# One PSUM eviction moved to VectorE, layer-norm sums moved to another bank and row, and the output projection issued one step earlier

## What was changed

The eviction of the second head of a pair goes from ScalarE to VectorE. In `ln_partA` for the next block, the sum of x goes to row 0 of `P[5]` and the sum of squares to row 64 of `P[4]`, and the first of them waits for the state update of the last pair and not for the eviction. `omk01` is called two steps behind `gapply`, and its waits are exchanged to fit the banks.

```diff
@@ ln_partA @@
+                        if stB_row:
+                            return e.matmul(stB[stB_row:stB_row + 1, :],
+                                            onesc_sb[:, 0:1],
+                                            scr16[:, sl:sl + 512],
+                                            start=(c == 0), stop=(c == 7),
+                                            tile_position=(0, stB_row),
+                                            skip_group_check=True)
                         return e.matmul(stB[0:1, :], onesc_sb[:, 0:1],
                                         scr16[:, sl:sl + 512],
                                         start=(c == 0), stop=(c == 7))
@@ ln_tail @@
                 m_var = p.do("vector", lambda e: e.scalar_tensor_tensor(
-                    st_f[0:1, 512:1024], sc_F[0:1, 0:512], -1.0, stB[0:1, :],
+                    st_f[0:1, 512:1024], sc_F[0:1, 0:512], -1.0,
+                    stB[stB_row:stB_row + 1, :],
                     ALU.mult, ALU.add), waits=[m_m2], mark=True)
@@ head pairs @@
-                    m_revB = p.do("scalar", lambda e, c=c: e.copy(
+                    m_revB = p.do("vector", lambda e, c=c: e.tensor_copy(
                         retj[64:128, 512 * c:512 * c + 512], P[5][64:128, :]),
                         waits=[m_ret_i[3], m_sq_prev[c % 2]], mark=True)
                     m_rev = m_revB
-                    m_retj_ev[c] = m_revB
+                    m_retj_ev[c] = Mark("m_vector", m_revB.value)
@@ layer norm of the next block @@
-                    ln1_ctx = ln_partA(m_x_next, P[4], P[5],
+                    ln1_ctx = ln_partA(m_x_next, P[5], P[4],
                                        xoff=4096 * ((j + 1) % 2),
                                        bufs=(ln1_f, ln1scr, ln1_b),
-                                       first_waits=[m_retj_ev[7]])
+                                       first_waits=[m_Mcast[7]],
+                                       stB_row=64)
@@ output projection @@
-                    if c >= 3:
-                        omk01(0, c - 3, extra=([prev_op[0], hoist_fin]
-                                               if c == 3 else []))
-                        omk01(1, c - 3,
-                              extra=([prev_op[1]] +
+                    if c >= 2:
+                        omk01(0, c - 2,
+                              extra=([prev_op[0]] +
                                      ([ln1_ctx[3]] if j + 1 < nj else [])
-                                     if c == 3 else []))
+                                     if c == 2 else []))
+                        omk01(1, c - 2, extra=([prev_op[1], hoist_fin]
+                                               if c == 2 else []))
...
-                    for k in (range(5, 8) if m < 2 else range(8)):
+                    for k in (range(6, 8) if m < 2 else range(8)):
```

More of the change, by code:

```diff
@@ L306, in build, with ln_partA @@
             m_x_next = load_x(1, []) if nj > 1 else None
-            def ln_partA(m_src, stA, stB, xoff=0, bufs=None, first_waits=()):
+            def ln_partA(m_src, stA, stB, xoff=0, bufs=None, first_waits=(),
+                         stB_row=0):
                 st_f, sc_F, st_b = bufs if bufs is not None else (stat_f, scrF, stat_b)
@@ L330, in ln_partA, with ln_tail @@
                     prev_mm[c % 2] = mm_stat
-                return ln_tail(stA, stB, xoff, (st_f, sc_F, st_b), mm_stat)
-            def ln_tail(stA, stB, xoff, bufs, mm_stat):
+                return ln_tail(stA, stB, xoff, (st_f, sc_F, st_b), mm_stat,
+                               stB_row=stB_row)
+            def ln_tail(stA, stB, xoff, bufs, mm_stat, stB_row=0):
                 st_f, sc_F, st_b = bufs
```

## What the kernel has to compute

```python
def block(x):                                     # x: 8 x 2048 x 1024
    x = x + attn(layernorm(x))
    return x + ffn(layernorm(x))

def attn(x):                                      # 16 heads of 64
    q, k, v = per-head products of x with wq, wk, wv
    scores = einsum('bsnd,btnd->bnst', q, k) * D  # D: gamma_n ** (s - t), causal
    ret = einsum('bnst,btnd->bsnd', scores, v)
    norm = (ret - mean) / sqrt(var + 1e-5) * gn_scale + gn_bias   # per head
    gate = x @ w1
    return (gate * sigmoid(gate) + norm) @ w2

def ffn(x):                                       # 8 experts, top 2, and a shared one
    return sum_e combine_e * (silu(x @ w1_e) @ w2_e) \
         + sigmoid(x @ sgw) * ((silu(gate) * up) @ shared_down)
```

## The kernel as it stood

| what | us |
|---|---|
| time, median of 2 runs (1909.41 to 1915.54) | 1912.47 |
| profiled execution, its own time | 1912.19 |
| span of the slowest core (the others from 1887.7) | 1910.7 |
| TensorE busy | 1528.1 |
| VectorE busy | 791.7 |
| ScalarE busy | 396.9 |
| from the start to 730 us (weights in, attention, router), span | 730 |
| the feed-forward stage behind it, span (TensorE busy 1080.53) | 1180.7 |

### One profiled run, no edit

The page is one execution under the profiler, slowest core; times in us unless marked ns, Lnnn a source line. Parts: engine busy times, 40 slices in busy tenths (PEclk is TensorE's granted clock), DMA queues, the critical chain, the costliest instruction groups (busy, mean ns, idle before and its releaser), DMA issues.

```text
span 1910.7 us, 20780 instructions; the slowest of 8 cores (1887.7 to 1910.7 us)
## 1 busy us (share of the span) xinstructions
PE 1528.1 (80%) x7156; PEld 614.5 (32%) x7156; DVE 791.7 (41%) x1502; ACT 396.9 (21%) x715; POOL 24.9 (1%) x34
## 2 busy tenths in 40 slices
PE   0665776767676557998999999999999999999950
PEld 0221221122121123443343444444444444443420
DVE  0376566567655643222233233333333333332333
ACT  2423332342342121110211111111211111111100
POOL 1000000000000000000000000000000000000000
PEclk9755765765585568999999999999999999999985
DMA  9000020020000054003203222032222202223025
GB/s 144 7 1 1 0 45 1 1 45 1 1 23 1 1 81 74 1 1 48 41 2 44 44 45 45 1 52 38 45 45 40 50 1 45 44 45 67 1 66 176
DMA packets 41351, 67.26 MB, mean 35 GB/s; under 512 B 3858, under 2 KB 16530, under 8 KB 41250
## 3 DMA queue, kind: packets, MB, share of 16 engines
q0 software_dynamic: 26432, 48.65, 16.2%
q1 hardware_dynamic: 14818, 17.29, 2.8%
HBM read 101.96 MB, written 12.58 MB: 60 GB/s over the span
## 4 chain that ended last, share of the span: by engine, by line
PE 63%; DMA 15%; DVE 8%; issue 4%; ACT 4%; DVEq 3%; ACTq 1%; POOL 0%; SPq 0%; POOLq 0%
PE P L1255 19%; PE P L1287 18%; DMA we_sb<-we 11%; PE P L666 3%; PE P L1120 3%; PE P L1173 3%; PE P L1131 3%; PE P L713 3%; PE P L916 3%; PE P L451 2%; DMA xj<-x 2%; DVE s_sb L697 2%; DMA x1rl<-x1s 2%; DVEq L883 1%; DVEq L97 1%
## 5 line engine op out<-in xcount | busy, mean ns | idle before, releaser
L1255 PE MATMUL P<-x2st,we_sb 128*128 128x512 bf16 x2048 | 453.9, 383 | 11.2 <-DMA we_sb<-we 11.2
L1287 PE MATMUL P<-htil,we_sb 128*128 128x512 bf16 x1984 | 437.9, 382 | 10.3 <-DMA we_sb<-we 10.2
L1266 ACT ACTIVATE hs_scr<-P 128x512 bf16<-128x512 f32 x256 | 152.9, 597 | 776.2 <-PE P L1255 773.9
L1255 PEld LDWEIGHTS P<-x2st,we_sb 128*128 128x128 bf16 x2048 | 199.2, 98 | 258.2 <-issue 27.6
L1299 DVE TENSOR_TENSOR acc<-acc,P 128x512 f32<-128x512 f32 x248 | 170.5, 688 | 259.4 <-PE P L1287 257.9
L1287 PEld LDWEIGHTS P<-htil,we_sb 128*128 128x128 bf16 x1984 | 194.8, 98 | 249.5 <-issue 19.8
L1273 DVE TENSOR_TENSOR htil<-hs_scr,bcomb 128x512 bf16<-128x512 bf16 x256 | 108.9, 425 | 355.8 <-ACT hs_scr L1266 355.8
L713 PE MATMUL P<-s_sb,vst 128*64 128x512 bf16 (+3 forms) x128 | 58.0, 453 | 49.0 <-DVE s_sb L697 49.0
L451 PE MATMUL P<-xlnj,w1a_sb 128*128 128x512 bf16 x256 | 66.8, 420 | 28.7 <-DVE xlnj L391 26.4
L690 DVE SCALAR_TENSOR_TENSOR s_sb<-P,gmn_sb,masks_sb 128x512 bf16<-128x512 f32 (+3 forms) x128 | 70.1, 548 | 36.8 <-PE P L672 36.8
L666 PE MATMUL P<-qt,kst 64*128 64x512 bf16 x128 | 73.6, 588 | 13.8 <-DVE ktok L598 6.7
(11 more groups left out here) (167 smaller groups left out, 1253.2 us busy)
## 6 DMA issues: line engine op xcount, KB each, us to landing
we_sb<-we POOLq DMA_DIRECT2D x16, 2048.0 KB, 14.5
out<-acc SPq DMA_DIRECT2D x4, 2048.0 KB, 8.7
xj<-x POOLq DMA_DIRECT2D x4, 1024.0 KB, 26.0
x1s<-xj SPq DMA_DIRECT2D x4, 1024.0 KB, 5.3
wgu_sb<-wgu POOLq DMA_DIRECT2D x1, 4096.0 KB, 32.0
x1rl<-x1s SPq DMA_DIRECT2D x4, 1024.0 KB, 10.9
w1a_sb<-w1a POOLq DMA_DIRECT2D x1, 2048.0 KB, 21.1
w2a_sb<-w2a POOLq DMA_DIRECT2D x1, 2048.0 KB, 34.1
```

The costliest lines, as they stand in the source:

```text
L1255: last = e.matmul(bank[:, :], we1_sb[:, 1024 * k + 128 * f:1024 * k + 128 * f + 128], x2st[:, ST * k + 512 * j:ST * k + 512 * j + 512], st ...
L1266: e.activation(hs_scr[:, hsl:hsl + 512], bank[:, :], AF.Silu),
L1287: last = e.matmul(bank[:, :], we2_sb[:, 1024 * f + 128 * m:1024 * f + 128 * m + 128], htil[:, pslot + 512 * f:pslot + 512 * f + 512], star ...
```

## Forecast, written ahead of the run

In the four attention blocks, some 620 of 1,910.7 us, TensorE was taken to wait on short ScalarE and VectorE chains. Terms 2.3 - 2.1 - 2.0 - 2.8 - 1.8 = -6.4 us from 1912.5 gave 1906, range 1897 to 1914.

## Timing with the edit

Run time stayed within half a per cent, down by 0.4%.

| | before | after |
|---|---|---|
| time, median (us) | 1914.5 (22 runs) | 1905.7 (23 runs) |
| lowest (us) | 1904.89 | 1898.83 |
| ratio, 95% interval | 1 | 0.996 (0.9949 to 0.9972) |
| span of the slowest core in the profiled execution (us) | 1910.7 | 1907.8 |

Some executions of either kernel, with a lower granted clock on one die or both, took up to 2129 us, so the ratio is taken over undisturbed runs alone, whose medians are 1911.7 (15 runs) and 1904.8 us (20 runs). 0.4% of 1914.5 us is 7.7 us (interval 5.4 to 9.8).

What follows compares the result with a forecast made beforehand.

Steps and rivals of the forecast that it cites:

- Block 3, where there is no state update: Head pairs of block 3: the shorter chain shows until the key eviction binds, 0.3 us a pair, 7 x 0.3 = -2.1 us.
- The copy: Head pairs, blocks 0 to 2: the eviction moved to VectorE delays its later evictions 0.38 us; net 0.11 a pair, +2.3 us.
- The last pair of each block: End of each attention block's head pairs: only the statistics follow, so they start sooner, 4 x 0.5 = -2.0 us.
- The layer-norm sums: Layer-norm statistics: sums in columns 0 and 64 should overlap, saving half of ScalarE's 5.7 us wait in three blocks, -2.8 us.
- One matmul fewer behind the last application: Output projection: three matmuls instead of four follow the last normalised block, 4 x 0.45 = -1.8 us.
- The rival: Attention blocks: whole 0.38 us delay survives in 21 pairs (+8.0), statistics don't overlap (0): +2.1, 1914.6 us; no separate chance given.

## Looking back

### Why the kernel became 0.4% faster, and which terms of the forecast held

The time fell from 1914.5 to 1905.7 us (medians; ratio 0.996, interval 0.9949 to 0.9972). The forecast was 1906 us, 6.4 us less than 1912.5, by five terms; the traces of the attention blocks (664 us, not the some 620 of the forecast) show 5.16 us less, means over the eight cores of one execution each. Of the five terms one held in size too, three had the right mechanism and were off by 0.8 to 1.2 us, and one failed. That the total came within 0.3 us of the median is in part luck: the failed term (2.2 us off) and the last pairs (0.8) gave less than forecast, and 1.2, 0.9 and 0.3 us the other way made up for most of it. The interval of the measured difference is itself 4.4 us wide.

**Main cause: two serial waits behind the head pairs became parallel.** The two evictions of a head pair (copies of its result out of PSUM) ran on ScalarE one behind the other, and the group-norm sums and everything queued on TensorE waited for both. On ScalarE and VectorE side by side they start within 0.02 us. And the two layer-norm sums, both into column 0 of the array, ran one after the other; with one sent to column 64 they overlap. With the eviction moved alone, the attention blocks took 661.85 us against 664.23 (2.4 us less); with the sums moved alone, 661.09 (3.1 us less), so the sums are the larger part. In the whole change the stretch between last eviction and first group-norm application fell by 4.23 us over three blocks, and block 3's head pairs by 2.99 us.

- **Block 3, where there is no state update, was to gain 0.3 us a pair, 2.1 in all.** Right mechanism, size too small: 2.99 us over seven intervals, 0.43 each, the same with the eviction moved alone. The forecast let the key eviction cut the gain. The trace shows why it didn't: before, the query eviction on VectorE sat idle 1.57 us for its product, and the copy of 0.69 us fitted into that; the key eviction ends at 610.84 us and the cross product behind it starts at 611.01.
- **The copy was to push VectorE back by 0.38 us in blocks 0 to 2, of which 0.11 a pair would survive, 2.3 us.** Right sign and mechanism, half the size: +1.13 us over 21 intervals, 0.05 each. VectorE was pushed back by more than forecast, 0.50 us (the state update starts 0.80 us after the first eviction and not 0.30), and yet less of it came through: the value eviction starts only 0.15 us later (3.23 us after the first eviction, against 3.08), and the products that TensorE makes behind it only 0.05 us later (286.57 - 282.78 = 3.79 us, against 289.31 - 285.57 = 3.74).
- **The last pair of each block was to gain 0.5 us, 2.0 in all.** In blocks 0 to 2, with the sums already overlapped, moving the eviction as well took 1.15 us off three blocks (52.64 to 51.49), 0.38 each. In block 3 nothing: 13.64 to 13.62 us, because there the square behind the two evictions started 0.51 to 0.55 us after the VectorE copy had ended, where in all other 31 pairs it was 0.14 us or less; why is open. So 1.2 and not 2.0.
- **The layer-norm sums were to overlap, 2.8 us.** Right. Moved alone they took 3.08 us off three blocks; with the sum of squares put back to row 0 and all else of the change kept, 3.59 us came back. The row alone does it, the swapped banks don't. The Trainium skill (TensorE: Matmul & The Clock Gate, "Packing small matmuls — row/col tiling") has matmuls at different tile positions run concurrently, the column following from where the output starts in PSUM. The trace agrees: 24 pairs with equal means of 587 ns, the two of the first pair of block 1 starting 0.01 us apart, and no idle time between the two.
- **One matmul fewer behind the last application was to save 0.45 us a block, 1.8 in all.** This step failed: the whole stretch behind the last application was 135.86 us against 135.44 before, and 134.79 with the whole change kept and only this part undone. The matmuls left there did take 1.44 us and not 1.87. But the next eight write to a bank that VectorE must first have read, and they started 1.67 us after the last application and not 1.80, in all 24 stretches of blocks 0 to 2: 0.13 us were won there, not 0.43. And they begin at the granted clock of 0.50 (1.2 GHz; eight matmuls in 3.57 us), which changes to 1.00 (2.4 GHz; eight in 1.90 us) on the way, so that a slow matmul saved in front of the change makes one that would have run fast run slow. At the same moment of the rise, the stretch was 0.09 us shorter a block with this part than without it (a fit through the 144 stretches of blocks 0 to 2 in six kernels, each within 0.05 us), 0.3 us in three blocks and not 1.4.

  What outweighs this is the moment of the rise, which the forecast left out: each us by which it comes later makes the stretch 0.47 us longer. It came 4.99 us after the last application in the changed kernel, 4.62 in the kernel before and 4.22 with only this part undone, means of 32 stretches; single stretches range from 2.8 to 6.4 us. Whether the part moved it isn't shown: in blocks 0 to 2 it came after 4.89 us in the changed kernel, and after 4.02 to 5.03 us in the four kernels without this part.

Left over are 0.47 us more in the gate and first pair (108.30 to 108.77); 0.26 of it also appears with the eviction alone.

**The price of the overlap is clock; what that costs isn't measured.** Before, TensorE reached 1.00 for some microseconds during the layer-norm sums or right behind them; overlapped, it stayed at 0.50 there on all eight cores in blocks 0 to 2, with the sums alone moved as well as in the whole change, and rose again when the sum of squares was put back to row 0 with the rest of the change kept. The gain of 3.08 to 3.59 us is what is left after this. A risen clock might have given more, since ScalarE still waited 3.2 us for the sums. The stretch behind the last application wasn't longer (135.13 against 135.44 us with the sums moved alone). With the rise the spread went too: from the last eviction to the first application the changed kernel took 17.10 to 17.11 us on all eight cores in block 1, where before it was 18.19 to 18.90.

**The rival** named in the forecast was 1914.6 us, just outside its own range: no overlap of the sums, and all of VectorE's delay surviving. The overlap is shown (3.2 us of waiting in place of 5.7), and of the delay a tenth survived.

**Open.** The traced stretches give 5.2 us and the times 7.7 (5.4 to 9.8). How the gain divides over the parts rests on one traced execution of each kernel: of the kernels with a part alone or a part undone, only the one with the eviction alone has a time clear of no change (ratio 0.9958 to 0.9994), and the sums alone, 3.1 us less in the traced blocks, have 0.998 to 1.0036. The feed-forward stage, which the change doesn't touch, took 1169.0 us before and 1169.9 after as means of the cores of one execution each, with 1158 to 1184 on single cores, so the rest can't be placed from one trace of each.

### What to carry to other kernels

When two reductions to one row feed the same step, give them different column groups of the array (here output rows 0 and 64): one argument was worth 3 us of the 5 here. Moving a copy to the less busy engine pays where that engine was idle in the same chain (0.43 us a pair), and costs only what outlasts its next idle stretch where it wasn't (0.05 us a pair). Before counting a matmul taken off the end of a chain at its full duration, look at what the next group waits for (here another engine's read of its bank, which left 0.13 us of 0.43) and at where the clock rises behind it. Forecast such a stretch by the moment of the rise, and give that moment a range: it varied over 3.6 us here, at 0.47 us each, which is more than the matmul was worth.

### What the runs showed of the hardware that was not expected

- During the layer-norm sums TensorE counted as busy for 1.43 and 1.64 of 2 us with overlapping pairs, and stayed at the clock of 0.50; with the same matmuls one after the other (1.98 and 1.71 of 2 us) it went to 1.00. It did so in all 72 cases of three kernels with the sums in one row, and in none of 72 with the sums in two.
- In the kernel before, the moment at which the clock rose behind the last application of block 0 ranged from 3.9 to 6.1 us over the eight cores, with the same program, and the stretch up to the next block followed it at 0.47 us for each us. The Trainium skill (TensorE: Matmul & The Clock Gate, "The HAM clock gate") says that this point varies from run to run of one kernel; the trace shows the same from core to core.
- ScalarE started 0.13 us after the end of a VectorE copy that it needed, and 0.08 us after one of its own. For the last pair of the last block it was 0.51 to 0.55 us on all eight cores, in the changed kernel and in the three experiments with this eviction on VectorE. It isn't explained.
